# Values relaid through memory, late loads in ScalarE's queue, and new orders on all engines of a transformer block

**Trace summary.** One profiled execution on the slowest core, in us unless ns is written; L12 is line 12 of the kernel. 1 busy time (PEld: TensorE's weight loads), 2 busy tenths in 40 slices (PEclk: granted clock), 3 DMA queues, 4 the chain that ended last, 5 costly groups with the idle time before them and its releaser, 6 DMA issues.

```text
span 90.4 us, 1486 instructions; the slowest of 8 cores (85.8 to 90.4 us)
## 1 busy us (share of the span) xinstructions
PE 75.0 (83%) x552; PEld 58.9 (65%) x552; DVE 58.0 (64%) x109; ACT 33.3 (37%) x37; POOL 56.1 (62%) x46
## 2 busy tenths in 40 slices
PE   5963369999979999469739899699999999989940
PEld 5952157878847778158437587478687678858830
DVE  4820750599933029902999969868987593686690
ACT  6006299545350530199009013832023354222000
POOL 7921990079999304229999999925194976355500
PEclk9999855699999999999999999999999999999997
DMA  2889999400135989993024583332004000001253
GB/s 39 227 246 295 294 329 287 174 8 0 33 83 163 265 301 335 312 110 30 0 55 97 99 299 80 77 73 51 0 0 102 22 0 0 0 4 52 96 200 116
DMA packets 5142, 11.19 MB, mean 124 GB/s; under 512 B 1040, under 2 KB 1424, under 8 KB 4880
## 3 DMA queue, kind: packets, MB, share of 16 engines
q1 hardware_dynamic: 5136, 11.11, 44.8%
HBM read 7.96 MB, written 1.05 MB: 100 GB/s over the span
## 4 chain that ended last, share of the span: by engine, by line
PE 31%; POOL 19%; DMA 18%; issue 15%; DVE 8%; SPq 4%; ACT 1%; POOLq 0%; DVEq 0%
PE b L648 14%; DMA stage_k<-in_wk 9%; DMA stage_q<-in_wf 9%; PE b L652 7%; POOL kT L348 5%; POOL qT L348 4%; POOL x_res L387 3%; POOL stage_q L376 3%; SPq L173 3%; PE o_ps L743 2%; PE b L762 2%; PE b L758 2%; DVE stage_v L563 2%; PE t_ps L701 2%; POOL v_t L370 2%
## 5 line engine op out<-in xcount | busy, mean ns | idle before, releaser
L648 PE MATMUL b<-wk_hi,xT 128*128 128x512 f32 x32 | 10.3, 450 | 5.7 <-ACT wk_hi L229 2.0
L648 PEld LDWEIGHTS b<-wk_hi,xT 128*128 128x128 f32 x32 | 6.6, 213 | 8.1 <-ACT wk_hi L229 4.4
L261 ACT ACTIVATE xTv<-xT 128x1024 fp32r<-128x1024 f32 x4 | 8.4, 2107 | 4.9 <-PE b L652 4.9
L348 POOL TENSOR_TENSOR qT<-q_raw,small 128x512 f32<-128x512 f32 x4 | 6.3, 1568 | 5.0 <-DVE q_raw L492 5.0
L648 PE MATMUL b<-wv_hi,xTv 128*128 128x512 f32 x32 | 8.5, 407 | 0.7 <-POOL wv_lo L138 0.7
L648 PE MATMUL b<-wq_hi,xT 128*128 128x512 f32 x32 | 8.8, 408 | 0.0
L648 PE MATMUL b<-wo_hi,oT 128*128 128x512 f32 x32 | 8.7, 412 | 0.0
L370 POOL TENSOR_TENSOR v_t<-v_t,small 128x512 f32<-128x512 f32 x4 | 5.1, 1285 | 4.4 <-DVE v_t L511 4.4
L443 DVE BATCH_NORM_STATS2 stat<-x_in 128x6 f32<-128x512 f32 x8 | 5.5, 687 | 3.6 <-DMA x_in<-in_x 3.5
L334 POOL TENSOR_TENSOR stat<-stat,minus_half 128x1 f32<-128x1 f32 x4 | 4.0, 1010 | 5.4 <-DVE stat L448 5.4
L648 PEld LDWEIGHTS b<-wv_hi,xTv 128*128 128x128 f32 x32 | 5.7, 188 | 2.4 <-issue 1.3
(11 more groups left out here) (72 smaller groups left out, 167.4 us busy)
## 6 DMA issues: line engine op xcount, KB each, us to landing
x_in<-in_x SPq DMA_DIRECT2D x4, 256.0 KB, 8.3
stage_k<-in_wk SPq DMA_DIRECT2D x2, 512.0 KB, 7.2
stage_q<-in_wq SPq DMA_DIRECT2D x2, 512.0 KB, 9.9
stage_v<-in_wv SPq DMA_DIRECT2D x2, 512.0 KB, 11.7
k_diag<-kT SPq DMA_DIRECT2D x16, 64.0 KB, 2.0
stage_q<-in_wf SPq DMA_DIRECT2D x1, 1024.0 KB, 7.7
stage_k<-in_wo SPq DMA_DIRECT2D x1, 1024.0 KB, 12.0
x_res<-in_res SPq DMA_DIRECT2D x4, 256.0 KB, 5.0
```

Source lines behind the costliest of these rows:

```text
L261: act.activation(xTv[:].rearrange("p (c j n) -> p c j n", c=2 * KC, j=QD), xT[t % 2][:].bitcast(F32).rearrange("p (c n j) -> p c j n", c=2 ...
L348: return pool.tensor_tensor(dst[:].rearrange("p (j n h) -> p j n h", j=QD, h=H), src[:].rearrange("p (h n j) -> p j n h", h=H, j=QD), smal ...
L648: pe.matmul(dst[:], cols(x_part, c), chunk(w, c), start=(first and c == 0), stop=False)
```

**Starting point.**

| | us |
|---|---|
| device time, median of 3 runs | 93.44 (92.96 to 93.61) |
| time of the profiled execution | 92.51 |
| its span, slowest core | 90.4 |
| cores | 85.8 to 90.4 |
| TensorE matmul busy | 75.0 (83%) |
| VectorE busy | 58.0 (64%) |
| GpSimd busy | 56.1 (62%) |
| ScalarE busy | 33.3 (37%) |

**Reference program.**

```python
def attention(x):                       # x is the normalised input
    q = rope((x @ Wq.T + bq).reshape(B, S, 16, 32))
    k = rope((x @ Wk.T + bk).reshape(B, S, 16, 32))
    v = (x @ Wv.T + bv).reshape(B, S, 16, 32)
    qk = einsum('bshd,bstd->bsht', q, k) / sqrt(32)
    out = einsum('bsht,bstd->bshd', softmax(qk), v)
    return swapaxes(out, 1, 2).reshape(B, S, E) @ Wo.T + bo

def ffn(x):
    alpha = mean(abs(weight), axis=1, keepdims=True)
    return x @ (where(weight >= 0, 1, -1) * alpha).T + bias

x = x + attention(layernorm(x))
x = x + ffn(layernorm(x))
```

**Change tried.** Values are computed from the same transposed input as q and k, VectorE adds a bias row and writes `v_b`, SyncE stores that to memory (`v_mem`), waits for the store to land, and loads it back in the layout that the attention reads: 2,048 pieces of 32 numbers for each tile. `xTv`, `values_T`, `values` and the bias on GpSimd are gone. The input's token order, the order within `kT` and `qT` and the pairs of the scores follow. The loads of the FFN weight, the output weight, the residual tiles and two rows are issued by ScalarE. The first half of the key weights is rounded by VectorE. The rest of the output weight (`lo`) is made in two halves by VectorE in place of GpSimd. All lists have new orders.

```diff
+            def move_values(t):
+
+                sp.wait_ge(v_done, t + 1)
+                sp.dma_start(v_mem[t], v_b[:]).then_inc(v_out[t], 16)
+                sp.wait_ge(v_out[t], 16)
+                if t >= 2:
+                    sp.wait_ge(o_mm, t - 1)
+                sp.dma_start(v_t[t % 2][:].rearrange("p (i d) -> p i d", d=D),
+                             v_mem[t].rearrange("(i p) (h d) -> (p h) i d", i=PAIRS, h=H)).then_inc(v_ld[t], 16)
...
             keys_diagonal(0)
-            sp.wait_ge(w_lo_done["q"], PARTS["q"])
-            weight("f", wf)
-            sp.wait_ge(w_lo_done["k"], PARTS["k"])
-            weight("o", wo)
             keys_diagonal(1)
-            load_res(0)
-            load_res(1)
-            row(fb_row, fb, fb_ld)
-            row(bo_row, bo, bo_ld)
+            move_values(0)
             probs_diagonal(0)
             keys_diagonal(2)
-            load_res(2)
-            load_res(3)
+            move_values(1)
             probs_diagonal(1)
             keys_diagonal(3)
+            move_values(2)
             probs_diagonal(2)
+            move_values(3)
             probs_diagonal(3)
...
         @block.scalar
+            def load_signs():
+                act.wait_ge(w_lo_done["q"], PARTS["q"])
+                act.dma_start(stage["f"][:], wf[0]).then_inc(w_ld["f"][0], 16)
+
+            def load_out_weights():
+                act.wait_ge(w_lo_done["k"], PARTS["k"])
+                act.dma_start(stage["o"][:], wo[0]).then_inc(w_ld["o"][0], 16)
...
-            split_hi("k", 0)
             xT_high(0)
             split_hi("k", 1)
-            xT_for_v(0)
             normal1(1)
...
             split_hi("v", 1)
+            load_signs()
+            load_out_weights()
             normal1(3)
             xT_high(2)
-            xT_for_v(1)
-            split_hi("o")
+            exponent(0)
             magnitudes()
-            exponent(0)
+            load_res(0)
+            load_res(1)
+            load_row(fb_row, fb, fb_ld)
+            load_row(bo_row, bo, bo_ld)
+            load_res(2)
+            load_res(3)
             xT_high(3)
             exponent(1)
-            xT_for_v(2)
+            split_hi("o", 0)
+            split_hi("o", 1)
...
         @block.gpsimd
             def biased(dst, src, at):
 
-                return pool.tensor_tensor(
-                    dst[:].rearrange("p (j n h) -> p j n h", j=QD, h=H),
-                    src[:].rearrange("p (h n j) -> p j n h", h=H, j=QD),
-                    small[:, at].unsqueeze(1).unsqueeze(1).broadcast_to([P, QD, NA, H]), ALU.add)
+                return pool.tensor_tensor(dst[:].rearrange("p (n h) -> p n h", h=H),
+                                          src[:].rearrange("p (h n) -> p n h", h=H),
+                                          small[:, at].unsqueeze(1).broadcast_to([P, 32, H]), ALU.add)
...
         @block.vector
+            def split_hi(n, part=0):
+                at = SPLITS[n][part]
+                dve.wait_ge(w_ld[n][part], 16)
+                dve.tensor_copy(w_hi[n][:, at], stage[n][:, at]).then_inc(w_hi_done[n], 1)
...
-            def values_T(t):
+            def value_bias(t):
                 dve.wait_ge(v_mm, t + 1)
-                if t >= 1:
-                    dve.wait_ge(v_turned_back, t)
-                dve.transpose(vT[:].rearrange("p (k h) -> p h k", h=H),
-                              v_ps[t][:].rearrange("p (h d) -> p h d", h=H)).then_inc(v_turned, 1)
...
+                if t == 0:
+                    dve.wait_ge(bv_ld, 16)
+                else:
+                    dve.wait_ge(v_out[t - 1], 16)
+                dve.tensor_tensor(v_b[:], v_ps[t][:], bv_row[:], ALU.add).then_inc(v_done, 1)
...
         @block.tensor
             def attend(t):
                 pe.wait_ge(p_diag_ld[t], QD * 16)
-                pe.wait_ge(v_done, t + 1)
+                pe.wait_ge(v_ld[t], 16)
...
-            keep_warm(WARM_UP[0])
+            keep_warm(11)
             x_T(0)
-            keep_warm(WARM_UP[1])
+            keep_warm(6)
             hi_hi_front(k_ps[0], 0, "k")
+            keep_warm(6)
             hi_hi_back(k_ps[0], 0, "k")
             lo_hi(k_ps[0], 0, "k")
+            x_T(1)
             hi_lo(k_ps[0], 0, "k", k_mm)
-            x_T(1)
-            hi_hi_front(q_ps[0], 0, "q")
-            hi_hi_back(q_ps[0], 0, "q")
-            lo_hi(q_ps[0], 0, "q")
             hi_hi_front(k_ps[1], 1, "k")
             hi_hi_front(q_ps[1], 1, "q")
             hi_hi_back(k_ps[1], 1, "k")
             hi_hi_back(q_ps[1], 1, "q")
+            hi_hi_front(q_ps[0], 0, "q")
+            lo_hi(q_ps[1], 1, "q")
+            hi_hi_back(q_ps[0], 0, "q")
             lo_hi(k_ps[1], 1, "k")
...
             ffn(0)
             y_T(2)
+            pe.wait_ge(alpha_done, 1)
+            out_project(3)
+            pe.wait_ge(x1_done, 2)
+            ffn(1)
             pe.wait_ge(x1_done, 3)
-            ffn(1)
+            ffn(2)
             y_T(3)
```

More of the change, by code:

```diff
@@ L29, with build @@
 BN, MEAN, VAR, VAR_EPS, RSTD, SHIFT, NEG_MEAN = slice(0, 6), 6, 7, 8, 9, 10, 11
-BQ, BK, BV, OFFS = slice(0, H), slice(H, 2 * H), slice(2 * H, 2 * H + D), 2 * H + D
-CONSTS = 2 * H + D + 2
-def build(nc, x, res, wq, wk, wv, wo, wf, bo, fb, ident, consts, out):
+BQ, BK, OFFS = slice(0, H), slice(H, 2 * H), 2 * H
+CONSTS = 2 * H + 2
+def build(nc, x, res, wq, wk, wv, wo, wf, bv, bo, fb, ident, consts, out, v_mem):
     with ExitStack() as ctx:
@@ L55, in build @@
         w_sign = sb("w_sign", KC * E, F32R)
-        alpha2, bo_row, fb_row = sb("alpha2", E), sb("bo_row", E), sb("fb_row", E)
+        alpha2, bv_row, bo_row, fb_row = (sb(n, E) for n in ("alpha2", "bv_row", "bo_row", "fb_row"))
         two_over_e = sb("two_over_e", P)
@@ L83, in build @@
         b0, b1, b2, b3 = (bank(f"b{i}") for i in range(4))
[L86 to L92, removed]
+        q_ps, k_ps, v_ps = [b3, b2, b2, b3], [b0, b1, b3, b0], [b0, b1, b2, b1]
+        projected, alpha_ps = [b0, b2, b1, b3], b3
+        ffn_ps, last_ffn_ps = [b0, b2, b1], [b0, b3]
+        x_in_ld, x_res_ld, k_diag_ld, p_diag_ld, v_out, v_ld, stored = (
+            sem(n, TILES) for n in ("x_in_ld", "x_res_ld", "k_diag_ld", "p_diag_ld", "v_out", "v_ld", "stored"))
+        eye_ld, small_ld, bv_ld, bo_ld, fb_ld = (sem(n) for n in ("eye_ld", "small_ld", "bv_ld", "bo_ld", "fb_ld"))
         w_ld = {n: sem(f"w{n}_ld", 2 if n in "qkv" else 1) for n in "qkvof"}
         HEAD, TAIL = slice(0, KC * E // 2), slice(KC * E // 2, KC * E)
-        WHOLE = slice(0, KC * E)
-        SPLITS = {"q": [HEAD, TAIL], "k": [HEAD, TAIL], "v": [HEAD, TAIL], "o": [WHOLE]}
+        SPLITS = {n: [HEAD, TAIL] for n in "qkvo"}
         PARTS = {n: len(parts) for n, parts in SPLITS.items()}
@@ L107, in build @@
             sem(n) for n in ("xT_tr", "q_mm", "k_mm", "v_mm", "s_mm", "o_mm", "a_mm", "yT_tr", "f_mm"))
-        xT_hi_done, xTv_done, exp_done, oT_hi_done, yT_hi_done = (
-            sem(n) for n in ("xT_hi_done", "xTv_done", "exp_done", "oT_hi_done", "yT_hi_done"))
+        xT_hi_done, exp_done, oT_hi_done, yT_hi_done = (
+            sem(n) for n in ("xT_hi_done", "exp_done", "oT_hi_done", "yT_hi_done"))
         bn1_done, ag1_done, var1_done, bn2_done, ag2_done, var2_done = (
             sem(n) for n in ("bn1_done", "ag1_done", "var1_done", "bn2_done", "ag2_done", "var2_done"))
-        xT_lo_done, q_turned, k_turned, v_turned, v_turned_back = (
-            sem(n) for n in ("xT_lo_done", "q_turned", "k_turned", "v_turned", "v_turned_back"))
+        xT_lo_done, q_turned, k_turned = (
+            sem(n) for n in ("xT_lo_done", "q_turned", "k_turned"))
         qT_done, kT_done, v_done, res_done, x1_fb_done = (
@@ L152, in _, with weight @@
         def _(sp):
[L153 to L157, removed]
+            def weight(n, w, part):
+                sp.dma_start(stage[n][:, SPLITS[n][part]], w[part]).then_inc(w_ld[n][part], 16)
             def load_x(t):
                 sp.dma_start(x_in[t][:], x[t]).then_inc(x_in_ld[t], 16)
-            def load_res(t):
-                sp.dma_start(x_res[t][:], res[t]).then_inc(x_res_ld[t], 16)
             def diagonal(t, dst, src, zeroed, src_done, read, ld):
@@ L191, in _ @@
             weight("q", wq, 1)
+            sp.dma_start(small[:], consts).then_inc(small_ld, 16)
             load_x(2)
@@ L194, in _ @@
             weight("v", wv, 1)
+            sp.dma_start(bv_row[:], bv.partition_broadcast(P)).then_inc(bv_ld, 16)
             load_x(3)
-            sp.dma_start(small[:], consts).then_inc(small_ld, 16)
             keys_diagonal(0)
-            sp.wait_ge(w_lo_done["q"], PARTS["q"])
-            weight("f", wf)
-            sp.wait_ge(w_lo_done["k"], PARTS["k"])
-            weight("o", wo)
             keys_diagonal(1)
-            load_res(0)
-            load_res(1)
-            row(fb_row, fb, fb_ld)
-            row(bo_row, bo, bo_ld)
+            move_values(0)
             probs_diagonal(0)
```

(149 more changed lines are left out.)

27 lines of the change are left out of this document (6 added, 21 removed).

**Outcome.** New time over old: 1.0212, so slower.

The change made the kernel slower: 95.33 us (94.45 to 95.98, 5 runs) beside 93.17 us (92.58 to 93.61) for the kernel before on the same chip, a ratio of 1.0212 with a 95% interval of 1.0154 to 1.027. The profiled execution took 95.35 us; its slowest core is core 3 with a span of 93.1 us, the others lie between 86.0 and 91.2 us.

The account below looks back on a forecast made before the run. The prediction took TensorE, less its stalls, to bound the kernel. Its terms, 2 + 3.5 + 0.5 - 1.5 = 4.5 us gained, gave 88.9 us, with a range of 85.8 to 93.0 us.

Parts of the forecast that it names:

- The clock of the first stretch: TensorE from 11 to 23 us: six warm-up matmuls fill a 2.0 us wait and hold the clock; 2 us gained of 3.4 possible.
- The late loads out of the keys' queue and the exponent ahead of the output weights: TensorE from 35 to 46 us: waits of 2.2 and 1.9 us for keys would mostly go; 3.5 us gained.
- The half with the exponent: Keys of tile 3 wait 1.9 us for the input's low part, as ScalarE rounds output weights first; the exponent goes ahead.
- The half with the keys: Scores of tile 1 wait 2.2 us for keys behind 2 MB of weights; late loads leave that queue.
- The trip: Store and load of the values in SyncE's list, mostly hidden behind projections; 1 us lost, plus 0.5 us for transfers contending.
- The passes for the values that leave three engines: Passes leave ScalarE, VectorE and GpSimd, off the path; 0.5 us gained.
- The rival, small pieces with probabilities and keys stuck behind them: Pieces take over 10 us a tile, stopping TensorE 2 us each beyond the gain; about 96 us; slower by over 1%: 0.12.

**Why the prediction was wrong.**

The forecast was 88.9 us, 4.5 us faster, and the kernel became 2.1% slower (95.33 against 93.17 us, interval 1.5% to 2.7%). The main cause of the slowdown is the trip of the values through memory: with that trip alone taken out (the values then lie in the wrong places), and all else of the change kept, the kernel took 91.55 us, 0.9949 of the kernel before on the same chip. That is 2.6% under the changed kernel's ratio of 1.0212, about 2.4 us. But without the trip the kernel is still only 0.5% faster, not 4.8%: the largest error of the forecast lies in another step, the gain of 3.5 us at the keys.

The steps are measured on TensorE's work, as a mean over the eight cores of one execution: its last matmul ended at 84.61 us in the kernel before, at 86.51 us in the changed kernel, and at 83.58 us in the changed kernel without the trip. The forecast of 4.5 us gained stands against 1.9 us lost, 6.4 us apart. Of these, 3.3 us lie in the gain at the keys, 1.4 in the trip, 1.1 in the end of the kernel, which was not counted, 0.5 in the passes that leave three engines, and 0.1 in the clock.

- **The clock of the first stretch, counted 2 us: right in size, its cause not tested alone.** The mean granted clock from 11 to 23 us went from 0.86 to 0.98 over the eight cores, and the first values' product starts 1.65 us sooner (1.87 us with the trip taken out). The 0.72 that I read was the lowest of eight cores (0.72 to 1.00). No run has the warm-up matmuls taken out, and the rounding on VectorE and the reordering lie in that number too.
- **The late loads out of the keys' queue and the exponent ahead of the output weights, counted 3.5 us: this is the step that failed by most.** With the trip taken out, TensorE's work from the first values' product to the first output projection takes 34.00 us, 34.23 us before: 0.2 us gained, not 3.5. The half with the exponent came, together with whatever else shortens that stretch: from the scores of tile 1 to those of tile 2, for as many matmuls, it takes 10.30 us in place of 12.82. The half with the keys has the wrong sign: from the first values' product to the scores of tile 1 it takes 13.80 us in place of 11.07 (14.13 us with the trip). The wait of tile 1's scores is gone, but ScalarE starts the 2 MB at 20.7 us, before the first keys are issued at 23.2 us (slowest core), and the keys' 64 KB transfers then need 6.7 us in place of 2. The scores of tile 0 wait 1.4 to 4.4 us on the eight cores, and on six of them the clock falls to 0.65 to 0.79 from 28 to 36 us. I had read only what the queue held up, not what the engines shared. The Trainium skill, page "DMA: Bandwidth & Descriptors", section "Issuing engines are not separate DMA queues", says that transfers started by different engines run on the same 16 DMA engines and interleave; the trace agrees: a queue of its own did not keep the 2 MB from the keys. Holding the weights until the first keys had landed brought the scores of tile 0 forward by 3 us, but the keys of tile 1 then waited beside the 2 MB, and with the trip in place nothing was left (95.15 us, a ratio of 1.0363). With the late loads back in SyncE's queue behind the first keys, and the trip kept, the stretch to the scores of tile 1 took 10.68 us and the kernel 93.61 us (ratio 1.013).
- **The trip, charged 1 us plus 0.5 us for contention: mis-sized, and enough to turn a small gain into a loss.** It cost 2.9 us of TensorE's end and 2.4 us by the ratios. I sized the load (7 us estimated, 4.0 us measured when quiet, 8.3 to 10.8 us for the first, beside the residual loads) and called it hidden behind projections. The values themselves are early enough. What was not counted is what stands behind them in SyncE's list: it waits for each store (up to 3.2 us, and 6.7 us with the weights held), and with the load's 2,048 pieces under way it issues four transfers of probabilities in 3.06 to 7.39 us (7.58 to 10.06 us with the weights held) in place of 2.4, and only then the next keys. With the weights held, the trip cost 5.9% by the ratios (1.0363 against 0.9773), and whole rows of 2 KB in place of pieces (values in wrong places) took the time from 95.15 to 91.80 us: there most of the trip's cost is the pieces, through the issuing behind them. For the change as it stands, with the weights not held, that share is not measured. The same page of the Trainium skill, section "Why small descriptors are slow (HBM only)", says that small pieces pay a fixed overhead each; the trace agrees, with 3.8 to 4.2 us median against 2.7 to 3.5 in rows for the same 256 KB (the medians of each core).
- **The passes for the values that leave three engines, counted 0.5 us gained: not seen.** No run isolates them; the sums leave nothing over for them, though a part of what the exponent's stretch gained may be theirs.
- **The end of the kernel, put at nothing: missed.** From the first output projection to TensorE's end the kernel lost 1.8 us. Of these, 0.76 us is the wait of tile 2's attention for its probabilities, gone without the trip, and about 1.1 us is the new order, in which the last input of the FFN is transposed only after the product of the tile before it, so that nothing covers its rounding. With the transposition put ahead, this stretch was 1.1 us shorter.
- **The rival, small pieces with probabilities and keys stuck behind them, about 96 us, given 0.12: right in kind, near in number partly by luck.** Keys and probabilities did stand behind the pieces, but only the first load took 8.3 to 10.8 us, the others about 4; the scores of tile 2 waited 0 to 3.3 us (mean 1.5) and the attention of tile 2 0.3 to 0.9 us, not 2 us in each tile. The trip took 2.4 us from a gain of 0.5%, not of 4.8%, and so the time came near 96 us.

By stretches of TensorE's path, means of eight cores, after against before: 1.65 us gained ahead of the first values' product, 3.13 lost at the scores of tile 0, 1.39 gained to the first output projection (3.0 gained, 1.6 given back to the trip), 1.81 lost in the tail; 1.90 us lost in all. The gain behind the first scores is not free of the loss ahead of them: with the weights held and no trip, where that loss is gone, this stretch gains 1.1 us and not 3.0.

What stays open: how the trip's cost divides between the wait for the store and the load when the loads beside it are moved, since moving the residual loads only moved the wait (95.16 us); and why SyncE's issuing slows down behind the pieces, which the runs show but do not explain.

**What to carry to other kernels.**

A transfer in a second queue is not out of the way: ask what small, urgent transfer will be under way when it starts. Holding the large one until that has landed helps only as far as the next urgent transfer, here the keys of tile 1, does not meet it instead. A round trip through memory costs more than its own latency: everything behind it in the issuing engine's list waits for the store, and then issues slowly while many small pieces are out, so price the first urgent transfer behind it. When one wait hides another, undoing one alone can show nothing: holding the weights gave 95.15 us with the trip in place, and was worth 1.8% once the trip was gone. And a stretch that gets shorter behind a new stall may only be catching up; measure both together before a gain is called right.

**What the runs showed of the hardware.**

- The issuing of a 64 KB transfer took 0.6 us when quiet. Four of them took 7.58 to 10.06 us behind one 256 KB load in 2,048 pieces with other loads under way, and 2.38 to 3.62 us behind the same bytes in 128 rows, though both loads landed about equally late (7.7 to 11.7 and 7.0 to 10.0 us). With no such load ahead of them, but other loads under way, four took 2.36 to 5.50 us.
- The 64 KB transfers of the first keys took 6.7 us on the slowest core beside 2 MB started from ScalarE; the median of all such transfers of keys in the kernel before is 2.0 us.
- A stall of TensorE can cost more than its length: after the wait of 3.2 us at the scores of tile 0 on core 3 the same 32 matmuls took 1.94 us in place of 1.08, at a granted clock of 0.50. But a stall of that length is not enough to say: after the wait of 3.2 us at the scores of tile 2, on the same core, they took 1.08 us at 1.00, and with the weights held the wait of 3.2 us at the same place on core 6 was followed by 1.92 us at 0.51. What makes the difference is not shown.
